# A four-layer graph network: earlier loads of two layers' weights, a later split of the bias rows, and stores of the last layer behind its gathers

## What was changed

The five weight loads become a function. For L = 0 it is called at the end of the first phase, for L = 1 in `gat_layer` behind the load of `w_qkv` and ahead of the reads of `x_and_h_rows`, for L = 2 where it was. VectorE splits the bias rows after the scores of the first tile, and SyncE copies the parts at the same step. The stores of the last layer are planned no earlier than one step behind the last gather. The keys of the dense fallback, which does not run here, get a buffer of their own.

```diff
+        def load_weights(sync, L):
+            d = layers_d[L]
+            sync.dma_start(w_proj[:], d["w_proj"].rearrange("(k p) n -> p k n", p=P)).then_inc(S["w_main"], 16)
+            sync.dma_start(cols[:, 0:cg1], d["cols"][:, 0:cg1]).then_inc(S["w_main"], 16)
+            sync.dma_start(rows[:], d["rows"]).then_inc(S["w_main"], 16)
+            sync.dma_start(w_1, d["w1"].rearrange("(k p) n -> p k n", p=P)).then_inc(S["w_main"], 16)
+            sync.dma_start(w_2, d["w2"].rearrange("(k p) n -> p k n", p=P)).then_inc(S["w_main"], 16)
...
                         qkv_sync(sync, "first", 0, stage, g, 0)
+                load_weights(sync, 0)
                 sync.wait_ge(S["scattered"], 16 * T)
...
-                plan = schedule(phase, [(step_at(g, tick - 10 * g), stage, g) for tick, stage, g in entries])
+                last_gather = max(gather_at)
+                plan = schedule(phase, [(max(step_at(g, tick - 10 * g), last_gather + 1 if stage == "store" else 0), stage, g)
+                                        for tick, stage, g in entries])
...
                     landed(sync, 0, 1)
-                    d = layers_d[L]
-                    (the five loads of load_weights)
+                    if L == 2:
+                        load_weights(sync, L)
...
-                    weights_landed(sync)
-                    sync.wait_ge(S["bias_parts"], L + 1)
-                    for k, part in enumerate((bias_hi, bias_mid, bias_lo)):
-                        for i in range(2):
-                            sync.dma_start(bias_3[k:k + 1, :, i * D:(i + 1) * D], part[0:1, :, :]).then_inc(S["bias_moved"], 16)
                     for u in range(END):
                         for t, j in gather_at.get(u, []):
                             if L == 2 and j == 0:
                                 load_own(t)
+                        if u == step_of["softmax", 0, 0]:
+                            sync.wait_ge(S["bias_parts"], L + 1)
+                            (the six copies of the bias parts)
...
+                    def bias_parts():
+                        weights_landed(dve)
+                        (the four VectorE instructions that split the bias rows, from ahead of the first step)
...
                             if kind == "softmax":
                                 chain_of["softmax", t] = bg.start(softmax(t))
+                                if t == 0:
+                                    bias_parts()
...
                 def gat_sync(sync):
                     load_qkv_weights(sync, 1)
+                    load_weights(sync, 1)
                     for a, b in HALVES:
                         both = xh_d[a * P:b * P, :].rearrange("(t p) c -> p t c", p=P)
                         sync.dma_start(h_in[:, a:b, :], both[:, :, D:]).then_inc(S["xh_landed"], 16)
```

More of the change, by code:

```diff
@@ L429, in first_sync @@
                 sync.wait_ge(S["w_qkv"], 32)
+                sync.wait_ge(S["w_main"], 16 * 5)
                 sync.wait_ge(S["x_landed_0"], 16 * 2)
@@ L708, in dense_attention @@
                 mask = sbuf("dense_mask", [P, NP], I32, ph)
-                kT = w_ff[:, 0:NP]
+                kT = sbuf("dense_keys_transposed", [P, NP], F32, ph)
                 vg = sbuf("dense_values", [P, T, P], F32, ph)
@@ L986, in layer_sync @@
                                 load_own(t)
+                        if u == step_of["softmax", 0, 0]:
+                            sync.wait_ge(S["bias_parts"], L + 1)
+                            for k, part in enumerate((bias_hi, bias_mid, bias_lo)):
+                                for i in range(2):
+                                    sync.dma_start(bias_3[k:k + 1, :, i * D:(i + 1) * D], part[0:1, :, :]).then_inc(S["bias_moved"], 16)
                         if L == 1:
@@ L1146, in layer_dve @@
                     chain_of, inverse_at = {}, {}
+                    def bias_parts():
+                        weights_landed(dve)
+                        dve.tensor_copy(bias_hi[:], rows[:]).then_inc(vec.sem, vec.one())
+                        dve.wait_ge(vec.sem, vec.n)
+                        dve.tensor_tensor(bias_rest[:], rows[:], bias_hi[:], ALU.subtract).then_inc(vec.sem, vec.one())
+                        dve.wait_ge(vec.sem, vec.n)
+                        dve.tensor_copy(bias_mid[:], bias_rest[:]).then_inc(vec.sem, vec.one())
+                        dve.wait_ge(vec.sem, vec.n)
+                        dve.tensor_tensor(bias_lo[:], bias_rest[:], bias_mid[:], ALU.subtract).then_inc(S["bias_parts"], 1)
                     def scores_of(t, j):
@@ L1264, in feed_forward @@
                             dve.tensor_tensor(xh_st[:, b, t % 2, D:], ps_o[:, 0, 0:GH], g_rows[:, 0:GH], ALU.add).then_inc(S["o0_free"], 1)
[L1266 to L1273, removed]
                     held = []
@@ L1402, in gat_sync @@
                     sync.wait_ge(S["w_qkv"], 64)
+                    sync.wait_ge(S["w_main"], 16 * 5 * 2)
                     for t in range(T - 3, T):
```

## The program it belongs to

```python
def transformer(x, adj, w_qkv, w_proj, b_proj, w1, b1, w2, b2, g1, be1, g2, be2):
    qkv = (layer_norm(x, g1, be1) @ w_qkv).reshape(n, 3, 8, 32)
    q, k, v = qkv[:, 0], qkv[:, 1], qkv[:, 2]
    scores = einsum('nhd,mhd->hnm', q, k) * 32 ** -0.5
    attn = softmax(where(adj != 0, scores, -inf), axis=-1)
    out = einsum('hnm,mhd->nhd', attn, v).reshape(n, 256)
    x = x + out @ w_proj + b_proj
    return x + gelu(layer_norm(x, g2, be2) @ w1 + b1) @ w2 + b2

def graph_attention(x, adj, Wt, bt, Wa, ba, Wp, bp, gamma, beta):
    h = x @ Wt.T + bt
    s = leaky_relu(h @ Wa.T + ba, 0.2)
    w = softmax(where(adj > 0, s, -9e15), axis=1)
    return layer_norm(x + (w @ h) @ Wp.T + bp, gamma, beta)
```

## The kernel as it stood

| stretch (us of the span) | what runs there | PE busy | DVE busy | POOL busy | granted clock |
|---|---|---|---|---|---|
| 250 to 300 | start of the layer L = 0 | 0.00 | 4.99 | 24.46 | 0.50 |
| 340 to 670 | middle of L = 0 | 269.88 | 274.12 | 231.94 | 0.90 |
| 990 to 1440 | L = 1 | 356.93 | 360.90 | 290.33 | 0.89 |
| 1500 to 1540 | start of L = 2 | 6.36 | 0.78 | 20.97 | 0.59 |
| 1540 to 1900 | middle of L = 2 | 275.81 | 309.99 | 235.44 | 0.84 |
| 1900 to 1997 | end of L = 2 | 72.22 | 42.50 | 25.41 | 0.85 |

### Its profile

How to read it: one execution, slowest core, us unless ns; L and a number is a source line. 1 busy time by engine, 2 the same in 40 slices (tenths; PEclk the granted TensorE clock), 3 DMA queues, 4 the chain that set the end, 5 groups by cost and what they waited for, 6 DMA issues and landing times. The chain is left out here.

```text
span 1997.0 us, 21691 instructions
## 1 busy us (share of the span) xinstructions
PE 1433.0 (72%) x6500; PEld 1064.0 (53%) x6500; DVE 1375.2 (69%) x3617; ACT 601.4 (30%) x1081; POOL 1005.3 (50%) x1167
## 2 busy tenths in 40 slices
PE   3777204988788873999248887889881498778886
PEld 2544102766566662776126665666650276556765
DVE  5979309887988741766098878887611888798880
ACT  3655100433242311233104332343320043123421
POOL 1000445777676601344557667667215467766741
PEclk9989655899898996999659988999895598889888
DMA  9998155666665504343646667666216466665630
GB/s 360 372 377 320 48 186 156 203 182 181 192 193 167 174 7 131 121 168 136 243 153 205 199 184 221 192 194 211 80 53 213 146 193 181 175 192 174 196 91 11
DMA packets 126560, 358.48 MB, mean 180 GB/s; under 512 B 29076, under 2 KB 46744, under 8 KB 123096
## 3 DMA queue, kind: packets, MB, share of 16 engines
q0 software_dynamic: 68336, 223.81, 37.2%
q1 hardware_dynamic: 52872, 129.48, 18.0%
q10 hardware_dynamic: 5216, 3.58, 0.6%
HBM read 293.40 MB, written 63.39 MB: 179 GB/s over the span
## 5 line engine op out<-in xcount | busy, mean ns | idle before, releaser
L1306 POOL DMA_INDIRECT gathered_edges<-node_rows,neighbour_rows x693 | 703.7, 1015 | 214.4 <-issue 198.1
L1026 PE MATMUL ps_a<-gathered_edges,identity_f 128*128 128x256 f32 x882 | 321.8, 480 | 372.2 <-DVE gathered_edges L1192 273.9
L1026 PEld LDWEIGHTS ps_a<-gathered_edges,identity_f 128*128 128x128 f32 x882 | 177.7, 228 | 469.2 <-DVE gathered_edges L1192 291.3
L1060 PE MATMUL ps_w<-ff_input_transposed,w_and_w 128*128 128x256 f32 x1248 | 309.4, 405 | 8.6 <-ACT ff_input_transposed L287 8.6
L1072 PE MATMUL ps_o<-w_and_w,ff_hidden 128*128 128x256 f32 x1248 | 292.8, 387 | 0.0
L1060 PEld LDWEIGHTS ps_w<-ff_input_transposed,w_and_w 128*128 128x128 f32 x1248 | 256.2, 207 | 50.9 <-ACT ff_input_transposed L287 11.3
L1154 DVE TENSOR_TENSOR query_times_key<-gathered_edges 128x512 f32<-128x512 f32 (+1 forms) x441 | 269.7, 615 | 17.1 <-DMA gathered_edges<-node_rows,neighbour_rows 7.4
L1160 DVE TENSOR_REDUCE edge_scores<-query_times_key 128x16 f32<-128x512 f32 (+1 forms) x441 | 267.9, 609 | 2.5
L1192 DVE TENSOR_TENSOR gathered_edges<-gathered_edges,ps_q 128x512 f32<-128x512 f32 (+1 forms) x441 | 267.0, 606 | 3.4 <-ACT ps_q L1102 2.6
L1072 PEld LDWEIGHTS ps_o<-w_and_w,ff_hidden 128*128 128x128 f32 x1248 | 237.5, 193 | 40.5 <-issue 9.0
L263 POOL TENSOR_SCALAR reciprocal_deviation<-mean_and_variance 128x2 f32<-128x2 f32 x91 | 25.3, 278 | 462.7 <-DVE mean_and_variance L237 462.1
(11 more groups left out here) (169 smaller groups left out, 1859.2 us busy)
## 6 DMA issues: line engine op xcount, KB each, us to landing
adj_by_target<-adj_by_target_tile SPq DMA_DIRECT2D x26, 1664.0 KB, 13.6
node_rows<-kvq_to_store SPq DMA_DIRECT2D x52, 384.0 KB, 2.5
gathered_edges<-node_rows,neighbour_rows POOLq DMA_INDIRECT x693, 3.8
adj_transposed<-adj_transposed_tile SPq DMA_DIRECT2D x26, 416.0 KB, 13.2
adj_transposed_in<-adj_transposed SPq DMA_DIRECT2D x26, 416.0 KB, 3.2
own_rows_by_place<-kvq_to_store SPq DMA_DIRECT2D x26, 384.0 KB, 2.7
gathered_edges<-own_rows_by_place SPq DMA_DIRECT2D x26, 384.0 KB, 4.4
node_rows<-x_nodes SPq DMA_DIRECT2D x52, 128.0 KB, 2.7
```

The costliest lines, as they stand in the source:

```text
L1026: pe.matmul(ps_a[:, 0:D], identf[:], ring[:, k % RING, 0, D:2 * D], start=(j == 0), stop=(j == duos[t] - 1)).then_inc(S["spread"], 1)
L1060: m = pe.matmul(ps_w[:, c % 2, j * 2 * P:(j + 1) * 2 * P], w_1[:, k, f * P:(f + 1) * P], h2T[:, k, :], start=(k == 0), stop=(k == KD - 1))
L1306: pool.indirect_dma_start(ring[:, k % RING, i, :], None, halves_d[table], bass.IndirectOffsetOnAxis(ap=nbr_row[:, t, c:c + 1], axis=0)).th ...
```

## Expected

VectorE's wait for weights bounds layer starts; VectorE and TensorE, tied together, set the pace in the middle. Gains 20 + 20 + 11 + 1 less 9 make 43 us, so 1951 us, between 1938 and 1968.

## Timing with the edit

Faster: a run takes 0.99% less time than it did.

The changed kernel took 1974.85 us (median of four executions, 1974.02 to 1976.18). Beside it the kernel before took 1992.97 us (1989.06 to 1997.74). The ratio is 0.9901, with a 95% interval of 0.9882 to 0.9921: 18 us faster, where 43 us were forecast, and outside the forecast range. The profiled execution took 1976.18 us, its span is 1974.4 us; that of before was 1997.0 us. The two traces thus differ by 22.6 us; the execution traced before was 6 us above the median of 1992.97 us, that of after 1 us above its own.

What follows compares the result with a forecast made beforehand.

Steps and rivals of the forecast that it cites:

- The moved stores: Last layer: moving the stores frees about 1.3 us each for gathers that seldom hold VectorE; gain 1 us.
- L = 0: Layer start: gathers from 270.84 us, first tile's data in by about 285 us, split paid behind them; gain about 20 us.
- L = 1: Layer start: VectorE idles as long as in L = 0, so it gains about 20 us too.
- L = 2: Layer start: first scores, about 6 us, under the weight wait, and 5.38 us for next own rows gone; gain 11 us.
- The graph attention layer: Its start: 2.6 MB of weights ahead of its first reads cost 9 us, all on the path.
- The rival: VectorE, started early, only follows the gathers, losing the head start; graph attention starts 12 us late: 2003 us; slower had 0.03.

## Afterwards

### Why the prediction missed

The direction was right, the size was not: 43 us were forecast, 18 us came in one set of executions and 25 us in another, 22.6 us between the two traces. The forecast put 0.94 on faster; with a margin of 2% the kernel is 1.0% faster and counts as the same, for which it had 0.03. The main cause of the gain is that VectorE no longer waits for weights ahead of a layer's first scores: 121.0 us of that wait became 6.7 us. The main causes of the shortfall are two small instructions on the GpSimd queue that the forecast passed over, the reciprocal deviations by which VectorE normalises two of the pairs of tiles: one held up by 20 stores, worth 10 us, and one held up by a stall, worth 6 us. (It is GpSimd's queue, and not that of SyncE, that issues most transfers here, 849 against 282.)

1. **The moved stores were forecast to gain 1 us; they cost 10 us and gave back 3 us.** It is the one term with the wrong sign. It counted what the gathers gain when the stores leave them, and put at nothing what stands behind the stores in their new place. The GpSimd queue also carries the reciprocal deviation of each pair; that of the last pair but one came behind 20 stores, at 1914.30 us for a variance ready at 1898.7 us, and VectorE idled 10.53 us. With the stores put back alone the kernel took 1963.99 us, with the stores left late but started behind that deviation 1964.18 us (one execution of four at 1973.18 us), against 1974.85 us beside them. In both the last two tiles take 30.9 us instead of 40.9 us.

2. **L = 0 was forecast to gain 20 us by its early loads and gained 10 us.** Six of the missing ten were lost between the first and the fourth tile, to a term that the forecast did not have. GpSimd stood idle 7.25 us ahead of the first pair's deviation, with the variance there. Before the change the variance came only at 343.5 us, and GpSimd idled 16.17 us for it, under which the stall lay; the earlier start uncovered it. With the reduction over the partitions ahead of the layer left out the stall went, and from the first to the fourth tile's output the kernel took 39.9 instead of 46.1 us (before the change 40.2 us). The other four are the first tile: its rows were put there by about 285 us, with VectorE's split of the bias rows right behind them, but the last wait for rows ended at 285.65 us and VectorE then had 3.2 us of scores to do ahead of the split, which the forecast put at nothing.

3. **L = 1 was forecast to gain 20 us and gained 16.8 us.** The mechanism was right, and the term was over-sized by the same end of the first tile: the last wait for rows ended at 982.16 us, the split began at 985.35 us. Nothing was given back behind it: 16.4 us at the first tile's output, 16.8 us at the last residual.

4. **L = 2 was forecast to gain 11 us at its start, by scores under the wait for weights and own rows read in time, and gained 10.0 us.** This step was right. With the split put back ahead of the first scores alone, this start lost 9.0 us by the timeline; the kernel took 1980.52 us, in another set than the 1974.85 us of the changed one.

5. **The graph attention layer was forecast to pay 9 us for the weights ahead of its first reads and paid 8.9 us.** That they agree so well is in part luck. By the forecast's own figures, 2.9 MB in 11 us, the 2.6 MB come to 9.9 us and not 9 us; 7.4 us were lost at the first conversion, where it had placed all of them, and 1.5 us arose behind it, on which there was no run. With these loads put behind the layer's reads the first conversion came 7.3 us earlier, counted from the end of L = 0, and the kernel took 1968.52 us against 1974.85 us beside it.

The sum with the measured terms is 10.0 + 16.8 + 10.0 + 3.4 - 8.9 - 10.0 = 21.3 us of the 22.6 us between the traces; the rest lies between the layers and behind the last pair. The rival, that VectorE only follows the gathers and gives the head start back, was right for the first tile of a layer alone: in L = 1 the lead of the first output stood to the end, and in L = 0 what was lost behind it was the stall.

What stays open: the kernel before varies by 7 us between sets of executions and the changed one hardly does, though its variants do (by 4 to 11 us within a set). In the 15 executions of the kernel before that ran beside the experiments a longer time mostly goes with a lower mean granted clock, from 1990.48 us at 0.861 to 2003.41 us at 0.854; which of the two brings the other no run tells. Nor is it shown why the kernel with the weights behind the reads of the graph attention layer gave back 2.4 us at the start of L = 1.

### What to carry to other kernels

When work is moved to another place on an engine's queue, read not only what it leaves but what stands behind it there: 26 us of stores that wait for nobody held back one small instruction for which two busier engines waited. When a start is brought forward, look for stalls that lay under the old wait, since they come to light in its place. And put loads that are needed later behind the reads on which the next stage waits, also when both are short.

### What the runs showed of the hardware

After a reduction over the partitions on GpSimd, the next plain arithmetic instruction there stalled for 7 to 8 us. In the trace of the changed kernel a pair of instructions named MODIFY_POOL_CONFIG stands at 329.8 us, between the last gather and the deviation, which begins at 336.97 us; another pair stands ahead of the reduction. In the kernel before it stands at 327.5 us, ahead of the wait of 16.17 us for the variance. In all six traces that have the reduction and the early start, GpSimd idled 7.2 to 8.0 us there with the variance ready. With the reduction left out both pairs are gone (only the one at the start of the program stays) and the deviation follows the gather at once. The gathers between the reduction and the stall ran with no such instruction. It happens once: at the same place in L = 1 the deviation starts at once.

The Trainium skill, GPSIMD Engine Reference, section Instruction dispatch, says that the first call to a freshly loaded kernel pays an IRAM load of approximately 6 us, with no visible instruction in the profile. The 7.1 us measured here, from the configuration to the first instruction, agree in kind and are a little longer. What is loaded, no trace here shows.
